# Waits by bank and half in the attention, another order of the first stages, and the setting up of constants moved, in a one-layer language model kernel

### What does this kernel compute?

```python
# B, T, C = 8, 1024, 256; H = 16 heads, DH = 16; E = 8 experts, K = 2, I = 256
h = hash(ids of token and token before)              # mod 65535
h = (embed[h] @ proj_w.T) * scale
x = layernorm(h)
q_lat, k_lat, v_lat = x @ Wq_down, x @ Wk_down, x @ Wv_down
q = concat(q_lat @ Wq_up_c, rope(q_lat @ Wq_up_e)); k likewise; v = v_lat @ Wv_up
att = softmax(causal(q @ k.T / sqrt(DH)))
h = h + (att @ v) @ Wc
x = layernorm(h)
comb = top2 of softmax(x @ gate_w.T), with a capacity for each expert
h = h + sum_e comb_e * (silu(x @ we_gate_e.T) * (x @ we_up_e.T)) @ we_down_e.T
      + (silu(x @ ws_gate.T) * (x @ ws_up.T)) @ ws_down.T
```

### What was edited?

1. Preparation: proj and scale are loaded here and the identity is kept from here, so that the towers start without a load of these three. The low parts of the weights are made one behind the high ones instead of after all of them.
2. Start of the towers: PE waits for no constants; the copy of w_out, its low part, and the bf16 copies of the identity and the mask are made inside the first projection. Order: embed 0, embed 1 (into the buffer x2), norm 0, projection 0 (with the statistics, root and application of norm 1 between its steps), projection 1, maxima. The loads of q and k for the first three units are issued between the stores of projection 1.
3. The first two norms and the last one are applied by VectorE, by tiles of 128x256, and no longer by GpSimd. The others stay on GpSimd.
4. Waits are split. A transposing group of a projection waits for its own bank's sum; the first product needs xl1 only in its last two matmuls; the attention waits for two banks at a time, its first two blocks of maxima may run ahead of that wait (q = 0 and 2), and the wait for v stands behind the first scores; back waits for each half of the sums. In back VectorE makes its four additions first and the eight statistics after them.
5. Shared experts: a run starts when the two gate and up banks are read, and the wait for the down weight stands behind the first gate and up products.

```diff
+            for dst, src in ((keep["proj"][0:DIM, :], io["proj_t"]), (keep["scale"][:], io["scale"])):
+                sp.dma_start(dst, src).then_inc(first_loaded, 16)
             sp.wait_ge(zero_made, 1)
             for piece in range(ZERO_FIRST):
                 zero_queue(sp, keep, piece)
+            sp.wait_ge(first_loaded, 16 * 2)
...
+            def low_part(n):
+                dve.wait_ge(eff_high, n + 1)
+                src, (high, low) = eff_parts(n)
+                tt(low, src, high, ALU.subtract).then_inc(eff_low, 1)
+
             for n in range(3 * KT):
                 dve.wait_ge(eff_made, n + 1)
                 ts(eff[:, n], ps[:, 1 + n, 0:H * 3 * HALF], DH ** -0.5 if n < KT else 1.0, None, ALU.mult).then_inc(eff_kept, 1)
-            for n in range(3 * KT):
-                dve.wait_ge(eff_high, n + 1)
-                src, (high, low) = eff_parts(n)
-                tt(low, src, high, ALU.subtract).then_inc(eff_low, 1)
+                if n:
+                    low_part(n - 1)
+            low_part(3 * KT - 1)
...
-                      + [f"{a}{x}" for k in range(4) for a, x in (("a", k), ("st", 2 * k), ("st", 2 * k + 1))]
+                      + [f"a{k}" for k in range(4)] + [f"st{t}" for t in range(TILES)]
...
             front1(0)
-            norm(f_dve, f_act, 0, hx, hx)
+            front1(1)
+            norm(n_dve, n_act, 0, hx, hx)
             front2(0)
-            front1(1)
-            norm(f_dve, f_act, 1, hx, hx)
+            front2(1)
             maxima()
-            front2(1)
 
             def batch(b, left):
                 for q in range(UB):
...
-            for dst, src in ((identf[:], io["identity"]), (proj[0:DIM, :], io["proj_t"]), (scale[:], io["scale"])):
-                sp.dma_start(dst, src).then_inc(first_loaded, 16)
...
+                    if b == 1 and s < 3:
+                        load_aug(0, s)
...
-                for q in range(3):
-                    load_aug(0, q)
                 move_max(0, 0)
...
-            pe.wait_ge(first_loaded, 16 * 3)
-            pe.wait_ge(const_made, 4)
...
-                if isinstance(b, int) and b < 2:
-                    pe.wait_ge(f_act.sem, f_act.by("h3", b))
-                else:
-                    pe.wait_ge(b_dve.sem, b_dve.by("a3", b - 2))
+                if at_first(b):
+                    pe.wait_ge(e_act.sem, e_act.by("h3", 1))
+                elif isinstance(b, int) and b == 1:
+                    pe.wait_ge(f_act.sem, f_act.end(0))
                 for n in range(4):
                     half, ct = divmod(n, KT)
+                    if b >= 2:
+                        pe.wait_ge(b_dve.sem, b_dve.by(f"a{n}", b - 2))
...
-                            pe.wait_ge(f_dve.sem, f_dve.by(f"xl{max(n, 1)}", b))
+                            pe.wait_ge(f_dve.sem, f_dve.by(f"xl{n}", b))
+                            pe.wait_ge(f_act.sem, f_act.by("xh1", b))
                         else:
                             pe.wait_ge(f_dve.sem, f_dve.by(f"{readers[(n - 4) % 3]}{(n - 4) // 3}", b))
                         products(pe, st[:, n % 4, :], lambda ct: [w[:, ct, side, k] for w in keep["w_qk"]],
-                                 lambda ct: [x[:, ct, BANK * c:BANK * (c + 1)] for x in (xn_h, xn_l)], KT).then_inc(f_pe.sem, 1)
+                                 lambda ct: [x[:, ct, BANK * c:BANK * (c + 1)] for x in (xn_h, xn_l)], KT,
+                                 None if n else (f_dve.sem, f_dve.by("xl1", b))).then_inc(f_pe.sem, 1)
...
-                if q == 0:
-                    pe.wait_ge(v_moved.sem, v_moved.end(b))
-
-                    if left >= UB:
-                        pe.wait_ge(f_act.sem, f_act.by("v1", b + 1))
-                    else:
-                        pe.wait_ge(b_dve.sem, b_dve.by("a3", b - 1))
                 if at_first(u):
                     pe.wait_ge(ones_loaded, 16 * UB)
-                if q == 2:
-
-                    if left >= UB + 2:
-                        pe.wait_ge(f_act.sem, f_act.by("h3", b + 2))
-                    if not at_first(b):
-                        pe.wait_ge(b_act.sem, b_act.end(b - 1))
-                        pe.wait_ge(b_dve.sem, b_dve.end(b - 1))
+
+                def banks_free(p):
+                    if q == 0:
+                        if left >= UB:
+                            pe.wait_ge(f_act.sem, f_act.by(f"v{1 + 2 * p}", b + 1))
+                        else:
+                            pe.wait_ge(b_dve.sem, b_dve.by("a3", b - 1))
+                    if q == 2:
+                        if left >= UB + 2:
+                            pe.wait_ge(e_act.sem, e_act.by("h3", b + 2))
+                        if not at_first(b):
+                            pe.wait_ge(b_act.sem, b_act.end(b - 1))
+                            pe.wait_ge(b_dve.sem, b_dve.by(("p3", "gate")[p], b - 1))
...
+                    ahead = s == 0 and q % 2 == 0
+                    if ahead:
+                        for k in blocks[0:2]:
+                            max_block(u + 2, (q + 2) % UB, k)
                     for p in range(2):
-                        if p and s == 0 and q == 0 and left >= UB:
-                            pe.wait_ge(f_act.sem, f_act.by("v3", b + 1))
+                        if s == 0:
+                            banks_free(p)
...
-                        for k in blocks[p:p + 1]:
+                        for k in blocks[p:p + 1] if not ahead else ():
                             max_block(u + 2, (q + 2) % UB, k)
+                    if s == 0 and q == 0:
+                        pe.wait_ge(v_moved.sem, v_moved.end(b))
...
-                pe.wait_ge(a_out.sem, a_out.before(UB * b + UB))
+                if at_first(b):
+                    pe.wait_ge(w_out_low, 1)
                 pe.wait_ge(a_exp.sem, a_exp.before(UB * b + UB))
                 for t in range(TILES):
+                    if t % 4 == 0:
+                        pe.wait_ge(a_out.sem, a_out.by(str(t // 4), UB * b + UB - 1))
...
-            act.wait_ge(const_loaded, 16 * 8)
-            a(w_out_h[:], w_out, ACT.Copy).then_inc(w_out_high, 1)
...
             def front2(b):
+                if at_first(b):
+                    act.wait_ge(const_loaded, 16 * 8)
+                    a(w_out_h[:], w_out, ACT.Copy).then_inc(w_out_high, 1)
...
+                    if at_first(b) and s == 2:
+                        rsqrt(n_dve, n_act, 1)
...
-            tt(w_out_l[:], w_out, w_out_h[:], ALU.subtract).then_inc(const_made, 1)
-            nc.vector.tensor_copy(identb[:], identf[:]).then_inc(const_made, 1)
-            nc.vector.tensor_copy(maskb[:], maskf[:]).then_inc(const_made, 1)
-            nc.vector.memset(keep["ones"][:], 1.0).then_inc(const_made, 1)
-            nc.vector.tensor_copy(keep["before"][:], big[:, 0, 0:P]).then_inc(const_made, 1)
-            ts(keep["limit"][:], keep["base"][:], float(CAP), None, ALU.add).then_inc(const_made, 1)
-            dve.wait_ge(const_made, 11)
+
+            def constants():
+                nc.vector.tensor_copy(identb[:], identf[:]).then_inc(const_made, 1)
+                nc.vector.tensor_copy(maskb[:], maskf[:]).then_inc(const_made, 1)
+                nc.vector.tensor_copy(keep["before"][:], yT[:, 0, 0:P]).then_inc(const_made, 1)
+                ts(keep["limit"][:], keep["base"][:], float(CAP), None, ALU.add).then_inc(const_made, 1)
+                dve.wait_ge(const_made, 9)
+                dve.wait_ge(w_out_high, 1)
+                tt(w_out_l[:], w_out, w_out_h[:], ALU.subtract).then_inc(w_out_low, 1)
...
+            def norm_input(run):
+                for k in range(4):
+                    dve.wait_ge(e_act.sem, e_act.by(f"h{k}", run))
+                    norm_stats(n_dve, run, input_of(run), (2 * k, 2 * k + 1))
+
+            def norm_apply(steps, run, src, out):
+                if steps is n_dve:
+                    dve.wait_ge(h_stored.sem, h_stored.by(run))
+                else:
+                    dve.wait_ge(x2_stored.sem, x2_stored.before(run))
+                    dve.wait_ge(scattered.sem, scattered.by(run - 1))
+                done = f_norm if steps is n_dve else b_norm
+                for t in range(TILES):
+                    ts(out[:, t, :], src[:, t, :], mv[:, t, 0:1], rstd[:, t:t + 1], ALU.subtract, ALU.mult).then_inc(done.sem, 1)
 
             def norm(steps, act_steps, run, src, out):
-                if steps is f_dve:
-                    norm_input(steps, run)
-                    norm_stats(steps, run, src, range(TILES))
+                if steps is n_dve:
+                    norm_input(run)
                 norm_var(steps, run)
                 norm_root(steps, act_steps, run)
+                norm_apply(steps, run, src, out)
...
+                    if at_first(b):
+                        if s == 0:
+                            norm_input(1)
+                        elif s == 1:
+                            norm_var(n_dve, 1)
+                        elif s == 3:
```

(125 more changed lines are left out.)

19 lines of the change are left out of this document (10 added, 9 removed).

### Where does the old version spend its time?

How to read it: one execution, slowest core, us unless ns; L and a number is a source line. 1 busy time by engine, 2 the same in 40 slices (tenths; PEclk the granted TensorE clock), 3 DMA queues, 4 the chain that set the end, 5 groups by cost and what they waited for, 6 DMA issues and landing times. The chain is left out here.

```text
span 2250.1 us, 34854 instructions
## 1 busy us (share of the span) xinstructions
PE 2047.0 (91%) x13321; PEld 1324.0 (59%) x13321; DVE 1426.8 (63%) x2866; ACT 1059.5 (47%) x1556; POOL 835.9 (37%) x1102
## 2 busy tenths in 40 slices
PE   5679999999999999999999999976999999989997
PEld 4525445545546436436446444435788888878886
DVE  3376786787686786786876877523355555545454
ACT  1405656665665664674764764652144444422120
POOL 3414234445446436436436314354100001017543
PEclk9859999999999999999999999996999999999998
DMA  5354545544525334244253343115343333337755
GB/s 192 100 80 123 119 117 147 145 135 128 113 57 139 95 71 143 68 99 136 59 115 120 70 96 86 52 63 207 114 139 127 127 127 127 113 111 235 243 186 180
DMA packets 177058, 275.78 MB, mean 123 GB/s; under 512 B 21916, under 2 KB 144284, under 8 KB 170652
## 3 DMA queue, kind: packets, MB, share of 16 engines
q1 hardware_dynamic: 162556, 237.89, 38.8%
q0 software_dynamic: 14336, 35.67, 5.0%
HBM read 138.39 MB, written 135.00 MB: 122 GB/s over the span
## 5 line engine op out<-in xcount | busy, mean ns | idle before, releaser
L1196 DVE TENSOR_REDUCE mx<-sm 128x1 f32<-128x512 f32 (+3 forms) x1216 | 745.3, 656 | 159.4 <-PE sm L712 151.7
L963 ACT ACTIVATE prob<-st 128x1024 f32<-128x1024 f32 (+3 forms) x768 | 593.0, 810 | 317.8 <-PE st L758 311.4
L712 PE MATMUL sm<-ka,qa 96*128 96x128 bf16 (+3 forms) x2304 | 448.6, 286 | 30.2 <-DMA ka<-qk_parts 17.0
L1068 POOL TENSOR_SCALAR_AFFINE_SELECT prob<-prob 128x256 f32<-128x256 f32 x512 | 207.0, 407 | 617.5 <-ACT prob L963 612.7
L758 PE MATMUL st<-qa,ka 99*128 99x512 bf16 (+3 forms) x1536 | 387.1, 335 | 34.7 <-ACT prob L963 16.4
L712 PEld LDWEIGHTS sm<-ka,qa 96*128 96x128 bf16 x2304 | 191.4, 100 | 334.0 <-DVE mx L1196 208.9
L773 PE MATMUL pv<-prob,v 128*32 128x512 f32 (+3 forms) x3072 | 330.7, 504 | 3.2 <-POOL prob L1068 2.7
L758 PEld LDWEIGHTS st<-qa,ka 99*128 99x128 bf16 x1536 | 130.6, 100 | 195.8 <-ACT prob L963 66.5
L1589 POOL DMA_INDIRECT room<-expert_out,gather_idx x128 | 124.7, 974 | 192.5 <-DMA expert_out<-eo 95.1
L1712 ACT ACTIVATE sil<-gu 128x512 f32<-128x512 f32 x64 | 38.3, 598 | 226.4 <-PE gu L1342 226.4
L1789 DVE TENSOR_TENSOR e_sil<-e_sil,gu 128x512 f32<-128x512 f32 x80 | 54.9, 686 | 132.4 <-ACT e_sil L1725 132.4
(11 more groups left out here) (213 smaller groups left out, 3670.4 us busy)
## 6 DMA issues: line engine op xcount, KB each, us to landing
qk_parts<-parts SPq DMA_DIRECT2D x64, 384.0 KB, 2.6
ka<-qk_parts SPq DMA_DIRECT2D x192, 128.0 KB, 7.9
queues<-zero SPq DMA_DIRECT2D x32, 640.0 KB, 7.0
xg<-queues SPq DMA_DIRECT2D x40, 512.0 KB, 4.3
expert_out<-eo SPq DMA_DIRECT2D x40, 512.0 KB, 2.9
qa<-qk_parts SPq DMA_DIRECT2D x32, 384.0 KB, 4.9
h_rows<-hx SPq DMA_DIRECT2D x8, 1024.0 KB, 4.5
qa<-qk_parts SPq DMA_DIRECT2D x32, 256.0 KB, 5.7
```

The lines of the kernel that those rows point to most:

```text
L712: ins = pe.matmul(sm[:, max_bank(k), w * x:w * (x + 1)], qa[0:AUG, slot, hh, P * i:P * (i + 1)], ka[0:AUG, slot, hh, k0:k0 + w], start=par ...
L963: a(prob[:, n % 4, :, off:BANK], st[:, 2 * p:2 * p + 2, off:BANK], ACT.Exp).then_inc(a_exp.sem, 1)
L1068: nc.gpsimd.affine_select(out=at, in_=at, compare_op=ALU.is_ge, fill=0.0, base=0, pattern=[[0, 2], [1, P]], channel_multiplier=-1).then_in ...
L1196: nc.vector.tensor_reduce(mx[:, heads[0]:heads[-1] + 1, i, part], sm[:, max_bank(k), 0:w * len(heads)].rearrange("p (h k) -> p h k", k=w), ...
```

### What were the times without the change?

| | before |
|---|---|
| median of 3 | 2254.03 us (2253.39 to 2256.62) |
| profiled execution | 2251.83 us, span 2250.1 us |
| PE busy | 2047.0 us (91%), 13321 matmuls |
| DVE busy | 1426.8 us (63%) |
| ACT busy | 1059.5 us (47%) |
| POOL busy | 835.9 us (37%) |
| granted clock of PE, mean | 0.955 |

### What was predicted before the run?

PE was taken to set the pace almost throughout. Savings of 25 us at the start, 7 at the end of the towers, 8 in the shared experts and 5 in the loop sum to 45 us, so 2209 us; range 2195 to 2224 us.

### What happened to the run time?

Run time went down by 0.84%.

| | before | after |
|---|---|---|
| median of 4 | 2254.61 us | 2234.69 us (2228.97 to 2239.53) |
| ratio | | 0.9916 (0.9902 to 0.9931) |
| profiled execution | 2251.83 us, span 2250.1 us | 2228.97 us, span 2227.1 us |
| PE busy | 2047.0 us | 2051.0 us |
| DVE busy | 1426.8 us | 1435.9 us |

The change saves 0.84%, about 20 us, where 45 us were forecast. A second measurement, with the kernel before run again beside it, gave a ratio of 0.9928 (0.9911 to 0.9944).

The account below looks back on a forecast made before the run.

Parts of the forecast that it names:

- the loop over the batches: Loop: split waits give perhaps 11 us, less about 1 us in each of six batches for statistics; net 5 us saved.
- the start: Start, up to the first scores: 26 us of waiting falls away, 6 us more gained, 7 us lost; 25 us saved.
- this block with 1 us in each of six batches: Loop: statistics in one block ahead of the copy of v and the low parts, 1 us in each of six batches.
- 11 us from the split waits: Loop: splitting the waits on v_next, with halves of the sums and the gate's wait, gives perhaps 11 us.
- norm 1 and the loads of q and k would hide behind matmuls: Start: with projection 1 directly behind projection 0, norm and loads hide behind matmuls; a 26 us stretch falls away.
- The last norm on VectorE: End of the towers: VectorE applies the norm in about 2.5 us instead of 9.64 us; 7 us saved.
- The experts: Shared experts: about 4 us of the down weight's 10.7 us wait and most of 5.3 us on out_s; 8 us saved.
- norm 0 on VectorE and the earlier begin: Start: norm 0 on VectorE, at 0.3 us a tile, and the earlier start of the towers give 6 us.
- VectorE's extra work: Projection 0: statistics, root, application and constants on VectorE and ScalarE delay projection 1, an estimated 7 us.
- The prediction's strongest way to a slower kernel: Loop: maxima starve ScalarE, batched statistics delay projections; 32 units lose 1.5 us or more each, 2262 us; slower: chance 0.03.

### Why was the prediction wrong?

The direction was right, and so were the places of the gains outside of the loop; the size was not: 2209 us forecast, 2234.69 us measured, outside of the range of 2195 to 2224 us. Two terms of the sum failed: the loop over the batches was to save 5 us and lost 9.6 us in the profiled execution, and the start was to save 25 us and saved 15.5 us.

**Main cause: the statistics in one block.** In the step that ends each batch, VectorE makes four additions and eight statistics. The change gathers the statistics into one block behind the last addition, where they had stood in pairs behind each. The prediction charged this block with 1 us in each of six batches and set it against 11 us from the split waits, for a net gain of 5 us in the loop. With the statistics alone put back behind each addition the changed kernel took 2210.19 us instead of 2234.69 to 2237.44 us: the block costs 24 to 27 us, about 4 us a batch. Put into the kernel before alone, it made that one slower by 0.45% (0.29 to 0.60%), 7 to 14 us; why it costs less there was not found. Two things make up the cost. First, VectorE has eight statistics (2.71 us) instead of two (0.75 us) between its last addition and the copy of v and the low parts xn_l, for which PE waits. PE's wait on xn_l rose from 7.6 us to 21.6 us in six projections. The prediction saw this wait, but sized it too small. The products start 4.6 us behind the last addition, against 3.3 us before the change and 2.7 us with the change but the statistics in pairs: the split waits move PE's transposes forward by 1 us, and the block throws that away as well. Against the pairs this makes 11.3 us in six batches. Second, the prediction left out the clock. PE idles 3.57 us ahead of the products of the first looped projection, and the granted clock over these products is 0.93 (0.88 to 0.93 in the profiled projections) where it was 1.00, so the products take 24.0 us and not the 22.6 us that they take with the statistics in pairs; over six projections the stretches up to the next scores take 9.6 us more. Within the stretch a matmul of 128x512 takes 0.63 us at 1.2 GHz and 0.40 us at 2.4 GHz (the rows are in the last section). With 14 useless matmuls a batch in the idle stretch the products started no earlier, but the clock stayed at 1.00 and the kernel took 2220.6 us: it was faster by doing more.

The Trainium skill, page "TensorE: Matmul & The Clock Gate", section "HAM oscillation — how this bites in real kernels", says that a wait between bursts of matmuls can throw the array back to half rate, so that the next burst starts cold. The trace agrees in part: the products behind the wait are slower (0.93 and not 1.00), but the first of them still ran at 2.4 GHz (0.40 us each).

**Second cause: the loads ahead of the stores.** The start was to save 25 us, and gave 15.5 us (198.04 to 182.50 us for the first scores). That norm 1 and the loads of q and k would hide behind matmuls was right: the wait of 17.0 us for k is gone. What was missed is that 27 loads, issued between the stores of projection 1, hold up these stores. Over these 29 us the DMA engines were busy to 0.93, against 0.32 in the same projection before (first line):

```profile
172.30:198.00 25.70, 24.64 (x139) 20.92 (x136) 13.67 (x22) 12.15 (x21) 13.12 (x11) 1.00 0.32 108
97.00:126.00 29.00, 25.52 (x121) 21.44 (x122) 14.10 (x21) 11.29 (x19) 12.81 (x12) 0.91 0.93 206
```

The stores of parts in these windows, with the median time from issue to landing in us at the end of the line, before and then after:

```profile
qk_parts<-parts SPq DMA_DIRECT2D x7, 384.0 KB, 2.6
qk_parts<-parts SPq DMA_DIRECT2D x8, 384.0 KB, 9.1
```

ScalarE waited 4.49, 4.88 and 6.59 us for the buffers to be stored, and VectorE, which has the last parts to make ahead of the maxima, began them at 132.5 us. With the loads of two of the three units moved behind the last store it began them at 127.07 us, the first scores started at 176.00 us, and the kernel took 2225.27 us. That gives back 6.5 of the 9.5 us that the start lacked. One wait for a store (5.35 us) stays there, behind the loads of the first unit; whether it makes up the other 3 us was not tried.

The Trainium skill, page "DMA: Bandwidth & Descriptors", section "Queues, rings and completion order", says that each DMA engine consumes the descriptors of a queue in ring order. The trace agrees: a store issued at 116.72 us, behind the last nine of these loads, landed at 130.17 us, just behind the last of them at 129.53 us, where the first store of the projection had landed in 2.5 us.

**What came out as forecast.** The last norm on VectorE saved 6.4 us, where 7 were forecast: its application takes 2.67 us instead of 9.64 us. The experts saved 10.7 us in the first profiled execution and 4.7 us in the second, where 8 were forecast; in the first the shared experts start 20.5 us behind the last norm's transposes instead of 26.6, and the rest is 4.6 us shorter. At the start 6 us were forecast for norm 0 on VectorE and the earlier begin: the products of projection 0 start at 67.34 us instead of 72.69 us, 5.4 us earlier. Projection 0 did delay projection 1 by VectorE's extra work, estimated at 7 us: PE stood 5.20 us ahead of it. The 11 us of the split waits fit the loop once the block is gone: with the statistics in pairs it takes 1285.2 us, against 1296.3 us before. No run split these waits off from the rest of the change in the loop.

**The rival.** The prediction's strongest way to a slower kernel was that the blocks of maxima ahead of the scores starve ScalarE in every unit and that the batched statistics hold up each projection. Its second half was the real loss, but six times only, and not in 32 units. With both causes mended the kernel took 2200.0 us. The forecast without its 6 us for the block is 2203 us, so the other terms add up well, though single ones missed by some us.

**What stays open.** In the first 10 us of an attention behind a looped projection the clock is 0.83 in three of six batches of the changed kernel (in one of six in its second profiled execution), and 1.00 in all of the kernel before. With the statistics in pairs, where PE idles only 1.6 to 1.8 us ahead of the products, it is 0.83 in five of six, and such a stretch up to the next embed takes 62.3 us instead of 60.4. With the block alone in the kernel before it was 0.83 in one of six. The blocks of maxima ahead of the scores or the waits for two banks at a time may shift PE's short pauses there; this was not tried. Nor is it known why the profiled executions of the changed kernel differ by 6 us from the start of the last back on (738.7 and 744.6 us).

### What carries over to other kernels?

Work that nobody waits for is best left in the holes of an engine, between the steps on which it waits; gathered into one block behind the last of them, it stands in front of whatever comes next on that engine. Here the block was 2.0 us longer than the pair that it replaced there (2.71 and 0.75 us), and PE started 1.9 us later in each batch. Price an added idle stretch of PE twice: by its length and by the slower matmuls behind it. A load that is moved forward into a stage that stores shares its queue with these stores: issue first what the next step needs, and the rest behind the last store.

### What did the hardware show?

Useless matmuls made a kernel faster: 84 of them (14 in each of six batches), in place of idle time, took 14 to 17 us off the kernel's 2235 to 2237 us. And 3.57 us without matmuls had a slower stretch behind them that did not begin at once: the first products ran at 2.4 GHz (0.40 us each), those 1.7 us later at 1.2 GHz (0.63 us), and from 4.9 us on they were fast again.

```profile
324.28 0.40 PE L1385 MATMUL st<-xn_h,w_qk_l 128*128 128x512 f32 x1
...
325.62 0.63 PE L1385 MATMUL st<-xn_h,w_qk_h 128*128 128x512 f32 x1
326.04 0.63 PE L1385 MATMUL st<-xn_l,w_qk_h 128*128 128x512 f32 x1
...
328.86 0.39 PE L1385 MATMUL st<-xn_h,w_qk_l 128*128 128x512 f32 x1
```

The same idle time did not always do it. Behind 3.57 to 3.72 us the clock over the products was under 0.95 in 17 of 18 projections (twice the changed kernel, once with the moved loads) and 1.00 in one. Behind 3.17 us, with the block in the kernel before, it was under 0.95 in four of six. Behind 1.2 to 1.8 us, in the kernel before and with the statistics in pairs, it was 1.00 in all.
